# An expert block's rows routed through DRAM into bins of one expert, and a causal mask added by VectorE

**Profile.** How to read it: one execution, slowest core, us unless ns; L and a number is a source line. 1 busy time by engine, 2 the same in 40 slices (tenths; PEclk the granted TensorE clock), 3 DMA queues, 4 the chain that set the end, 5 groups by cost and what they waited for, 6 DMA issues and landing times. The chain is left out here.

```text
span 735.7 us, 14969 instructions
## 1 busy us (share of the span) xinstructions
PE 723.3 (98%) x5760; PEld 607.3 (83%) x5760; DVE 384.0 (52%) x1004; ACT 405.2 (55%) x1430; POOL 111.2 (15%) x154
## 2 busy tenths in 40 slices
PE   8999999999999999999999999999999999999997
PEld 6785778877998998877878888888989777889886
DVE  2748566466345355444674565445263755653341
ACT  3554566358376265765574476484546555645551
POOL 2312011001102013120120002021032300000220
PEclk9999999999999999999999999999999999999999
DMA  7960000300000040312000300000210003000000
GB/s 266 418 273 1 1 2 1 114 2 2 5 16 9 5 137 2 119 65 73 1 2 1 115 1 2 5 22 6 73 66 1 1 2 115 1 2 8 1 2 14
DMA packets 11972, 35.92 MB, mean 49 GB/s; under 512 B 3584, under 2 KB 7808, under 8 KB 8704
## 3 DMA queue, kind: packets, MB, share of 16 engines
q1 hardware_dynamic: 10368, 33.06, 12.3%
q10 hardware_dynamic: 1152, 0.87, 0.4%
q0 software_dynamic: 384, 1.05, 0.4%
HBM read 33.93 MB, written 1.05 MB: 48 GB/s over the span
## 5 line engine op out<-in xcount | busy, mean ns | idle before, releaser
L915 ACT ACTIVATE probs<-scores,minus_max 128x128 f32<-128x128 f32 x520 | 183.5, 377 | 85.0 <-DVE minus_max L1021 84.2
L915 ACT ACTIVATION_READ_ACCUMULATOR probs<-scores,minus_max 128x1 f32 x520 | 112.3, 216 | 0.0
L1021 DVE TENSOR_REDUCE minus_max<-scores 128x4 f32<-128x512 f32 (+1 forms) x136 | 87.2, 659 | 41.6 <-PE scores L654 15.1
L575 POOL TENSOR_TENSOR rstd<-var_eps,minus_half 128x1 f32<-128x1 f32 x64 | 35.3, 552 | 441.7 <-DVE var_eps L977 441.7
L582 POOL TENSOR_TENSOR probs<-probs,inv_total 128x512 f32<-128x512 f32 x64 | 66.5, 1047 | 137.3 <-DVE inv_total L1028 137.0
L689 PE MATMUL attended<-table,probs 128*128 128x128 f32 x520 | 75.3, 275 | 0.1
L435 ACT ACTIVATE probsT<-attended 128x512 f32<-128x512 f32 (+1 forms) x87 | 49.7, 583 | 42.4 <-PE attended L689 42.0
L689 PEld LDWEIGHTS attended<-table,probs 128*128 128x128 f32 x520 | 59.6, 141 | 14.1 <-issue 9.8
L795 PEld LDWEIGHTS products<-xnT,w_ff 128*128 128x128 f32 x512 | 59.4, 192 | 3.9 <-issue 3.4
L795 PE MATMUL products<-xnT,w_ff 128*128 128x128 f32 x512 | 61.3, 276 | 0.9 <-DVE xnT L438 0.9
L855 PE MATMUL products<-w_ff,keys 128*128 128x256 f32 x256 | 58.3, 382 | 0.3 <-ACT keys L940 0.3
(11 more groups left out here) (159 smaller groups left out, 1269.0 us busy)
## 6 DMA issues: line engine op xcount, KB each, us to landing
w_ff<-in_one SPq DMA_DIRECT2D x8, 1024.0 KB, 4.9
w_ff<-in_three SPq DMA_DIRECT2D x8, 1024.0 KB, 4.8
w_mlp_gate<-in_mlp_gate SPq DMA_DIRECT2D x1, 1408.0 KB, 18.9
w_mlp_up<-in_mlp_up SPq DMA_DIRECT2D x1, 1408.0 KB, 19.3
w_down<-in_down SPq DMA_DIRECT2D x1, 1280.0 KB, 19.7
w_one_kv<-in_one_kv SPq DMA_DIRECT2D x1, 1024.0 KB, 7.8
w_one_q<-in_one_q SPq DMA_DIRECT2D x1, 1024.0 KB, 8.9
w_one_o<-in_one_o SPq DMA_DIRECT2D x1, 1024.0 KB, 9.9
```

Of the source, the lines that this page charges most:

```text
L575: nc.gpsimd.tensor_tensor(rstd[:, n:n + 1], var_eps[:, n:n + 1], minus_half[:], ALU.pow).then_inc(s_rstd, 1)
L915: last = nc.scalar.activation(probs[n % RING][:, j, :], scores.bank(key)[:, j * P:(j + 1) * P], ACT.Exp, bias=minus_max[:, b, h + j:h + j ...
L1021: nc.vector.tensor_reduce(minus_max[:, b, h:h + g], scores.bank(key)[:, 0:g * P].rearrange("p (h k) -> p h k", h=g), AX.X, ALU.max, negate ...
```

**Old kernel.**

| | before |
|---|---|
| median of 3 runs | 738.57 us (738.03 to 739.15) |
| profiled execution, its own time | 737.56 us |
| its span in the trace | 735.7 us, granted clock 1.00 |
| TensorE matmuls | 723.3 us, 98% |
| ScalarE | 405.2 us, 55% |
| VectorE | 384.0 us, 52% |
| GpSimd | 111.2 us, 15% |
| bytes moved by DMA | 35.92 MB |
| TensorE's longest wait | 1.1 us, at the start |

**Task.**

```python
vm = expert_mask(token_type_ids)[..., None]
...
scores = jnp.einsum('bhqd,bhkd->bhqk', q * scale, k)
if causal:
    mask = jnp.tril(jnp.ones((q.shape[-2], k.shape[-2]), dtype=bool))
    scores = jnp.where(mask, scores, jnp.finfo(jnp.float32).min)
p = jax.nn.softmax(scores.astype(jnp.float32), axis=-1).astype(q.dtype)
...
hidden_states = hidden_states + cctx @ cdense_w
mi = rms_norm(hidden_states, ln_post_attn_w)
v_out = jax.nn.silu(mi @ v_gate) * (mi @ v_up) @ v_down   # 256 -> 688 -> 256
l_out = jax.nn.silu(mi @ l_gate) * (mi @ l_up) @ l_down
hidden_states = hidden_states + jnp.where(vm, v_out, l_out)
```

**Modification.** Tokens of sequences 0 to 4 and of 5 to 7 form two teams. A "plan" step counts the tokens of expert v and gives each token a row of its team's DRAM array, v from the front and l from the end; an array has one bin of 128 rows more than the team has sequences, so that every bin holds one expert's rows. After "wo.cross" GpSimd scatters a sequence's 128 rows by an indirect DMA; the sync queue loads a bin once its whole team is scattered; the bin passes the MLP with one expert's weights, which are loaded into one of two buffers, the expert chosen from a register for the bins in the middle; the bin is stored, and GpSimd gathers each sequence's rows for "three" once all bins of its team are stored. There are ten bins where there were eight blocks. The kv, q, o and feed-forward weights of "three" are loaded over those of "one" after their last use, where before "three" had kv, q and o of its own. The mask matmuls go: VectorE adds the mask from the bank into SBUF and takes the maxima there, and ScalarE reads the sums in SBUF. ORDER is new throughout.

```diff
+TEAMS = ((0, 1, 2, 3, 4), (5, 6, 7))
+BINS = [(g, j) for g, team in enumerate(TEAMS) for j in (0, len(team), *range(1, len(team)))]
+BUFFERS = 3
+EXPERT = {n: 0 if j == 0 else 1 for n, (g, j) in enumerate(BINS) if j in (0, len(TEAMS[g]))}
+TEAM = {q: g for g, team in enumerate(TEAMS) for q in team}
...
-              ("wo", "self"): "cross", ("wo", "cross"): "mlp", ("down", "mlp"): "three", ("wo", "three"): "three_ff"}
+              ("wo", "self"): "cross", ("rows", "mlp"): "mlp", ("gather", "three"): "three", ("wo", "three"): "three_ff"}
...
+def slot(block, q):
+
+    if block == "mlp":
+        return q % BUFFERS
+    return (BATCH + q if block in ("three", "three_ff") else q) % SLOTS
...
+nT.mlp:00s q.one:61s mcT:70 rows.mlp:10 turn.cross:50s rows.mlp:20 soft.cross:53 xn.mlp:10 scores.one:60 soft.one:60
+inv.cross:50 turn.cross:52v gate:70 rT.cross:50s gu.mlp:00 xn.fuse:70 gu.mlp:01 gu.mlp:02 inv.one:60 turn.cross:53s
+scores.one:61 xn.one:70 soft.one:61 values.cross:50 xn.mlp:20 nT.one:70v turn.one:60v soft.one:62 inv.one:61
...
+turn.cross:70v inv.cross:70 kv.three:03s ckv.cross:71 turn.cross:72s gather.three:10 kv.three:01v xn.three:10
+turn.cross:71s turn.cross:73s rT.cross:70s kv.three:10v values.cross:70 nT.three:10v kv.three:00v gather.three:00
+q.three:10s wo.cross:70 kv.three:20s xn.three:00 scores.three:10 soft.three:10 soft.three:11 nT.three:00v q.three:11v
+inv.three:10 inv.three:11 q.three:00v scores.three:11 rows.mlp:60 soft.three:12 soft.three:13 xn.mlp:60 q.three:01v
+turn.three:10v kv.three:23v nT.mlp:60s kv.three:22v inv.three:13 rows.mlp:70 turn.three:11v scores.three:00
+inv.three:12 soft.three:00 gu.mlp:60 gu.mlp:61 gu.mlp:62 gather.three:20 turn.three:13s turn.three:12v rows.mlp:80
...
+        expert_gu = [sb(f"expert_gu{b}", [P, DC, GU * P]) for b in range(2)]
+        expert_down = [sb(f"expert_down{b}", [P, DOWN, D]) for b in range(2)]
...
+        rows_in = [nc.dram_tensor(f"rows_in{g}", ((len(team) + 1) * P, D), F32).ap() for g, team in enumerate(TEAMS)]
+        rows_out = [nc.dram_tensor(f"rows_out{g}", ((len(team) + 1) * P, D), F32).ap() for g, team in enumerate(TEAMS)]
...
+            def load_expert_gu(n, e):
+
+                sp.dma_start(expert_gu[n % 2][:].rearrange("p c n -> p (c n)"),
+                             a["expert_gu"][e].rearrange("o p n -> (o p) n")).then_inc(s_expert_gu[n % 2], 16)
+
+            def load_expert_down(n, e):
+
+                sp.dma_start(expert_down[n % 2][:].rearrange("p c n -> p (c n)"),
+                             a["expert_down"][e].rearrange("o p n -> (o p) n")).then_inc(s_expert_down[n % 2], 16)
+
+            def expert_of(n):
+
+                if n in EXPERT:
+                    return slice(EXPERT[n], EXPERT[n] + 1)
+                sp.wait_ge(s_place, 2)
+                return bass.ds(sp.value_load(which[0:1, n:n + 1], min_val=0, max_val=1), 1)
...
+                load_expert_gu(n, expert_of(n))
+                load_expert_down(n, expert_of(n))
+            sp.wait_ge(s_zero, BUFFERS + 1)
+            for g, team in enumerate(TEAMS):
+                sp.dma_start(rows_in[g].rearrange("(j p) d -> p j d", p=P),
+                             bin_x[0][:].unsqueeze(1).to_broadcast([P, len(team) + 1, D])).then_inc(s_zeroed, 16)
...
+                if key in last_use:
                     products.wait_full(sp, key)
-                    load_ff(kind, next_ff[key])
-                if key in slot_given_up and q + SLOTS < BATCH:
-                    if kind == "ff1":
+                    load_shared(kind, "three")
...
+                if kind == "rows":
+
+                    g, j = BINS[q]
+                    m = q % BUFFERS
+                    if q >= BUFFERS:
+                        sp.wait_ge(s_rows_out[q - BUFFERS], 16)
+                    for p in TEAMS[g]:
+                        sp.wait_ge(s_scattered[p], 16)
+                    sp.dma_start(bin_x[m][:], rows_in[g][j * P:(j + 1) * P, :]).then_inc(s_rows[m], 16)
+                if kind == "gu" and i == 2 and q + 2 < len(BINS):
+                    products.wait_full(sp, key)
+                    load_expert_gu(q + 2, expert_of(q + 2))
+                if kind == "down":
+                    if q + 2 < len(BINS):
                         products.wait_full(sp, key)
-                        load_x(q + SLOTS)
-                    else:
-                        attended.wait_full(sp, key)
-                        load_ctx(q + SLOTS)
-                        load_side(q + SLOTS)
+                        load_expert_down(q + 2, expert_of(q + 2))
+                    products.wait_emptied(sp, key)
+                    g, j = BINS[q]
+                    sp.dma_start(rows_out[g][j * P:(j + 1) * P, :], bin_x[q % BUFFERS][:]).then_inc(s_rows_out[q], 16)
...
+                    if kind == "gather":
+
+                        for n_bin, (g, j) in enumerate(BINS):
+                            if g == TEAM[q]:
+                                pool.wait_ge(s_rows_out[n_bin], 16)
+                        if q < SLOTS:
+                            pool.wait_ge(s_scattered[BATCH + q - SLOTS], 16)
+                        else:
+                            pool.wait_ge(s_stored[s], 16 * (q // SLOTS))
+                        pool.indirect_dma_start(x[s][:], None, rows_out[TEAM[q]],
+                                                bass.IndirectOffsetOnAxis(ap=row_of[:, q:q + 1], axis=0)).then_inc(s_gathered[q], 16)
...
+                if (kind, block) == ("wo", "cross"):
+
+                    pool.wait_ge(s_place, 2)
+                    pool.wait_ge(s_zeroed, 16 * len(TEAMS))
+                    products.wait_emptied(pool, (kind, block, q, 0))
+                    pool.indirect_dma_start(rows_in[TEAM[q]], bass.IndirectOffsetOnAxis(ap=row_of[:, q:q + 1], axis=0),
+                                            x[s][:], None).then_inc(s_scattered[q], 16)
...
-                        for e in range(2):
-                            mm(banks[e][:], ident_bf[:], causal[:].unsqueeze(1).to_broadcast([P, GROUP, P]), start=True, stop=False)
                         for c in range(DC):
                             for e in range(2):
                                 rows = slice(32 * (2 * i + e), 32 * (2 * i + e) + 32)
                                 last[e] = mm(banks[e][:, c * 256:(c + 1) * 256], queries[s][rows, c * P:(c + 1) * P],
-                                             keys[s][rows, c * 256:(c + 1) * 256], start=False, stop=(c == DC - 1))
+                                             keys[s][rows, c * 256:(c + 1) * 256], start=True, stop=True)
...
-                    have("two_mlp")
+                    pe.wait_ge(s_expert_gu[q % 2], 16 * (q // 2 + 1))
                     key, bank = fill(kind, block, q, i)
                     copied(("nT", block, q, 0))
-                    n = min(2, FC - 2 * i)
-                    for g, name in enumerate(("mlp_gate", "mlp_up")):
-                        for j in range(n):
-                            t = 2 * i + j
-                            for c in range(DC):
-                                last = mm(bank[:, (2 * g + j) * P:(2 * g + j + 1) * P], w[name][:, c, t * P:(t + 1) * P],
-                                          xnT[s][:, c, 0, :], start=(c == 0), stop=(c == DC - 1))
+                    for j in range(min(4, GU - 4 * i)):
+                        t = 4 * i + j
+                        for c in range(DC):
+                            last = mm(bank[:, j * P:(j + 1) * P], expert_gu[q % 2][:, c, t * P:(t + 1) * P], bin_xnT[s][:, c, :],
+                                      start=(c == 0), stop=(c == DC - 1))
                     products.filled(last, key)
 
                 elif kind == "down":
+                    pe.wait_ge(s_expert_down[q % 2], 16 * (q // 2 + 1))
                     key, bank = fill(kind, block, q, 0)
-                    copied(*[("gu", block, q, j) for j in range(-(-FC // 2))])
-
-                    mm(bank[:], gated_up(s, 0, 1), w["down_rest"][:], start=True, stop=False)
-                    for t in range(2 * FFULL):
-                        e = t // FFULL
-                        last = mm(bank[:, e * D:(e + 1) * D], gated_up(s, 1 + t, 1), w["down"][:, t, :],
-                                  start=False, stop=(t == 2 * FFULL - 1))
+                    copied(*[("gu", block, q, j) for j in range(3)])
+                    for t in range(DOWN):
+                        last = mm(bank[:, 0:D], bin_hidden[s][:, t * P:(t + 1) * P], expert_down[q % 2][:, t, :],
+                                  start=(t == 0), stop=(t == DOWN - 1))
...
+                elif kind == "plan":
+
+                    pe.wait_ge(s_votes, 1)
+                    key, bank = fill(kind, block, q, 0)
+                    pairs = [(team, d) for team in TEAMS for d in range(1, len(team))]
+                    mm(bank[:, 0:BATCH], earlier[:], votes[:], start=True, stop=not pairs)
+                    for team, d in pairs:
```

(175 more changed lines are left out.)

347 lines of the change are left out of this document (184 added, 163 removed).

**After the run.** The edit saved 4.3% of the run time.

The change took the kernel from 738.36 to 706.44 us (medians of 4 runs each on one chip); the ratio is 0.957 with a 95% interval of 0.9548 to 0.9592. The four runs of the changed kernel spread from 703.99 to 710.5 us, those of before from 738.03 to 739.15. The profiled execution is the 703.99 us one, so the trace explains a fall from 737.56 to 703.99 us; the 2.4 us from there to the median were not traced.

What follows compares the result with a forecast made beforehand. TensorE was taken to bound the kernel: 738.6 us less a net 60 us of its work gives 678 us, and some 9 us of exposed landings lead to 687 us, 8 times in 10 between 676 and 701.

Steps and rivals of the forecast that it cites:

- the matmul time removed: On TensorE: 35.5 us of gate and up, 17.7 us of down products and 9.5 us of mask matmuls go.
- what is given back: VectorE's mask passes, 22 us, mostly hidden, and exposed latency of bin loads and gathers through DRAM, some 9 us.
- the price of a landing: Bin loads and gathers through DRAM: two hops of 2.3 us, about 4.6 us, of which half a microsecond is exposed.
- TensorE bounds the kernel: Whole kernel before: TensorE busy in 98% of the span, its waits at most 1.1 us, VectorE and ScalarE near half.
- Net 60 us: TensorE's matmuls removed, less 2.5 us for added transposes and plan products: 738.6 - 60 = 678 us.
- Half a microsecond exposed at each of 18: Ten bin loads and eight gathers: other blocks' matmuls cover most of each one's 4.6 us, leaving some 9 us in all.
- One 128 KB store takes 2.3 us to land: DMA through DRAM: a store's landing time, applied to two hops per bin load or gather, about 4.6 us.
- reloaded weights are asked for long before use: Weight reloads: requested well ahead of need; the forecast gave them no cost of their own.
- Most of it hidden: VectorE's added mask, 32 passes of some 0.69 us, 22 us: mostly hidden under a half-idle engine whose gating multiplies also fall.

**Why the prediction was wrong.**

The forecast was a gain of some 51 us, to 687 us within 676 to 701; the chip gave 706.44. The direction and the main mechanism held: TensorE sets the end, and fewer matmuls make the kernel faster. Two terms of the sum were mis-sized: the matmul time removed, by 7.3 us, and what is given back, by 10.2. The second holds the step that failed, the price of a landing: rows were taken to land as an undisturbed store does, though reloaded weights move at the same time.

The main cause of the gain is the work taken from TensorE. Counting each matmul record of the two traces only until the next one starts, gate and up fell from 79.9 to 49.6 us, down from 42.0 to 26.4, and the mask's 8.4 us went: 54.3 us. TensorE's busy time was 723.3 us before and 670.6 in a variant of the change whose bins (128 rows of one expert each) are loaded early and whose matmuls all ran at full clock, so 52.7 us went net; the other 1.6 us are what was added (transposes, plan) and small shifts elsewhere.

The main cause of the shortfall against the forecast is the bins' rows, which land late beside the weight loads. In that variant every bin was loaded as soon as the rows of its sequences were scattered to DRAM, into six buffers in place of three, and the kernel took 686.27 us, 20 us less than the change as made.

- "TensorE bounds the kernel": right. It was busy in 98% of the span before, in 96% after, and in 98% again with the bins loaded early.
- "Net 60 us" of matmuls removed: too much by 7.3 us. The sum took the busy times of groups as prices, but records overlap at the ends of each run of a group. In the trace before, eight records of "up" run from 678.51 us for 1.06 us, yet the next eight start at 679.40, 0.89 us later: 0.111 us per record, where 94.7 us over 704 records gave 0.135. All matmul groups of before add up to 822 us in a busy time of 723.3. The Trainium skill, "Perfetto Trace Analysis", Identifying the Most-Contended Engine, calls matmul busy time a poor measure of how close a kernel is to its roofline, because matmuls are pipelined; that they overlap is what the two sums show. The eight records, and the next eight, in the timeline of the kernel before:

```profile
678.51 1.06 PE L868 MATMUL products<-xnT,w_mlp_up 128*128 128x128 f32 x8
679.40 1.06 PE L868 MATMUL products<-xnT,w_mlp_gate 128*128 128x128 f32 x8
```

- "Half a microsecond exposed at each of 18" landings, 9 us: the wrong shape and too little. Eight gathers and most bins cost TensorE next to nothing; four waits for bins' rows cost it 4.50 + 3.80 + 3.15 + 1.81 = 13.3 us. With 0.6 us elsewhere idle time rose by 13.9 us, from 12.4 to 26.3.
- "One 128 KB store takes 2.3 us to land", taken for every hop, and "reloaded weights are asked for long before use": each true by itself, and together the step that failed. The reloads stand in the same queue as the small transfers. Four of the ten bin loads, issued with nothing ahead of them, landed in 1.9 to 2.2 us; the six issued behind weights took 4.4 to 7.1. With every reload left out the median landing was 2.0 us and the kernel took 686.65 us. The Trainium skill, "DMA: Bandwidth & Descriptors", Queues, rings and completion order, says that the sync engine owns one ring on each of the 16 DMA engines and that descriptors are consumed in ring order; these landings agree with it. That the shared queue does it is not shown, however: a gather in GpSimd's queue that met a weight load took 4.0 us where the others took 2.7 to 2.9, and with the reloads left out it took 2.8, so a transfer of another queue can be delayed too; the bins' loads were not tried there.
- The clock was left out. Before, it was granted in full throughout; in the profiled execution after, two stretches at half clock, 10.2 us in all, began near the end of the waits of 4.50 and 3.80 us. TensorE worked in 9.3 us of them, so by an estimate half of that, 4.7 us, was lost; TensorE's whole busy time, 675.9 us, is 5.3 us above the 670.6 with the bins loaded early. Sixteen matmul records with w_o took 6.60 us in the first of them, against 3.62 at full clock in the kernel before. The Trainium skill, "TensorE: Matmul & The Clock Gate", HAM oscillation, describes such a fall after waits for DMA; the trace agrees for these two waits, which came to TensorE by way of VectorE. The four runs of the change, 703.99, 705.1, 707.79 and 710.5 us, had mean clocks of 0.993, 0.991, 0.982 and 0.982, so their spread goes with this term; only the first was traced. With the bins loaded early the clock was 0.998 in the profiled run, and four runs lay within 1.3 us.
- "Most of it hidden" of the 22 us that VectorE adds: the price was right (32 passes, 21.9 us), but the mask is no separate term. With the mask put back on TensorE the kernel took 726.96 us, and TensorE waited 10.2 us for banks that ScalarE had not yet freed; with the mask alone moved in the kernel before it took 742.18 us against 738.93. Whether an order of steps made for it would let the routing do as well with the mask on TensorE was not tried.

For the profiled executions' spans this makes 735.7 - 52.7 of matmuls + 5.3 of longer busy time, most of it the clock, + 13.9 of idle time = 702.2 us. That the kernel with the loads issued early ends near the forecast is a coincidence: the forecast had 60 us of matmuls removed and 9 us of waits; that kernel has 52.7 us removed, no wait for a bin and 1.0 us more idle time than before, and 735.7 - 52.7 + 1.0 = 684.0 us is its span.

**What to carry to other kernels.**

Before small transfers that an in-order engine waits for are put into a queue, look at what else moves around the same moment: here a load of 128 KB landed in 2 us or in 7, by what was issued just ahead of it in the same queue. Three more buffers, with the small loads issued as soon as their data exist, were worth as much here as leaving all the weight reloads out. Price a matmul by the distance from one start to the next, not by a group's busy time, and judge a change that moves work between engines together with its order of steps, since one part of it can be worth nothing, or more than its matmuls, in another order.

**What was not expected of the hardware.**

A wait of TensorE cost more than its length: 4.50 us of idle time was followed by 6.59 us of work at a mean clock of 0.55. The length alone does not tell when this happens: the 3.15 us wait of the same execution was followed by full clock, while in the run with the mask back on TensorE one of 2.37 us, at 112.09 us, was followed by 6.8 us at half clock.
